# Pair sums of a product-key layer made on PE into a PSUM ring

**Profiler page.** How to read it: one execution, slowest core, us unless ns; L and a number is a source line. 1 busy time by engine, 2 the same in 40 slices (tenths; PEclk the granted TensorE clock), 3 DMA queues, 4 the chain that set the end, 5 groups by cost and what they waited for, 6 DMA issues and landing times. The chain is left out here.

```text
span 2140.9 us, 25113 instructions
## 1 busy us (share of the span) xinstructions
PE 1745.9 (82%) x9243; PEld 1348.5 (63%) x9243; DVE 1434.4 (67%) x2505; ACT 954.0 (45%) x1527; POOL 810.7 (38%) x473
## 2 busy tenths in 40 slices
PE   6996989999987456856477687984999669999998
PEld 3664646666643446755466635663888549999998
DVE  3555657767612999999999625567445586666666
ACT  2432145555435366565566412222221145666564
POOL 3710000000003758646676122101554127666765
PEclk8996999999989678878788888995999869999999
DMA  3003100000010000000000040000000201111000
GB/s 113 1 1 133 35 12 1 0 1 1 0 60 0 0 1 1 1 1 1 1 1 1 1 187 1 1 0 0 1 1 1 101 21 55 45 50 45 26 1 21
DMA packets 16186, 49.28 MB, mean 23 GB/s; under 512 B 3640, under 2 KB 4544, under 8 KB 14016
## 3 DMA queue, kind: packets, MB, share of 16 engines
q1 hardware_dynamic: 16064, 47.68, 6.3%
HBM read 46.62 MB, written 1.05 MB: 22 GB/s over the span
## 5 line engine op out<-in xcount | busy, mean ns | idle before, releaser
L1277 POOL TENSOR_TENSOR WB_sb<-SC_sb 128x2025 f32<-128x2025 f32 x36 | 191.9, 5359 | 611.4 <-ACT SC_sb L1298 560.8
L2083 DVE SCALAR_TENSOR_TENSOR x_sb<-bank,SC_late_sb,x_sb 128x256 f32<-128x256 f32 x512 | 206.3, 476 | 128.8 <-PE bank L2014 128.8
L2119 POOL TENSOR_TENSOR l_a_lo_sb<-SC_late_sb,l_a_hi_sb 128x512 fp32r<-128x512 f32 x136 | 177.3, 1306 | 64.1 <-ACT SC_late_sb L2104 64.1
L1192 PE MATMUL bank<-ident_sb,WB_sb 128*128 128x128 f32 (+1 forms) x1152 | 142.0, 288 | 38.3 <-ACT WB_sb L1325 38.3
L1192 PEld LDWEIGHTS bank<-ident_sb,WB_sb 128*128 128x128 f32 (+1 forms) x1152 | 140.2, 203 | 40.3 <-ACT WB_sb L1325 40.1
L2014 PE MATMUL bank<-l_w_hi_sb,l_a_hi_sb 128*128 128x256 f32 x544 | 153.7, 282 | 1.1 <-DVE x_sb L2078 1.1
L2014 PE MATMUL bank<-l_w_hi_sb,l_a_lo_sb 128*128 128x256 f32 x544 | 153.9, 283 | 0.0
L2014 PE MATMUL bank<-l_w_lo_sb,l_a_hi_sb 128*128 128x256 f32 x544 | 153.9, 283 | 0.0
L1277 POOL TENSOR_TENSOR SC_sb<-SC_sb 128x2025 f32<-128x2025 f32 x21 | 114.0, 5449 | 82.3 <-PE bank L1192 82.3
L2099 ACT ACTIVATE SC_late_sb<-bank 128x512 f32<-128x512 f32 x136 | 80.2, 590 | 143.1 <-PE bank L2000 143.1
L1261 DVE SCALAR_TENSOR_TENSOR WB_sb<-WB_sb,l_thr_sb,WA_sb 128x2025 f32<-128x2025 f32 x36 | 130.9, 3637 | 9.7 <-ACT WA_sb L1319 9.7
(11 more groups left out here) (387 smaller groups left out, 4547.7 us busy)
## 6 DMA issues: line engine op xcount, KB each, us to landing
WA_late_sb<-experts SPq DMA_DIRECT2D x68, 256.0 KB, 2.7
WB_sb<-l_gu SPq DMA_DIRECT2D x1, 5632.0 KB, 20.3
WB_sb<-l_dn SPq DMA_DIRECT2D x1, 3072.0 KB, 27.1
ctx_sb<-ctx SPq DMA_DIRECT2D x2, 1024.0 KB, 4.9
WB_sb<-l_w SPq DMA_DIRECT2D x2, 1024.0 KB
WA_sb<-l_wq SPq DMA_DIRECT2D x1, 2048.0 KB, 12.0
WA_sb<-l_wo SPq DMA_DIRECT2D x1, 2048.0 KB, 17.9
WB_sb<-l_up_e SPq DMA_DIRECT2D x1, 2048.0 KB, 9.8
```

The source lines that it names most:

```text
L1192: last = nc.tensor.matmul(bank[c // 4][0:m, (c % 4) * P:(c % 4 + 1) * P], ut[i % NS][:, c * P:c * P + m], k.ident[:], start=(h == 0 and c ...
L1277: nc.gpsimd.tensor_tensor(ut[i % NS].rearrange("p (a b) -> p a b", b=K_NK), sim[:, t, h, :].unsqueeze(2).to_broadcast([P, K_NK, K_NK]), si ...
L2083: last = nc.vector.scalar_tensor_tensor(k.x[:, t, :], src[:, m * D:(m + 1) * D], route[:, t, i - R_SHC:i - R_SHC + 1], k.x[:, t, :], ALU.m ...
L2119: nc.gpsimd.tensor_tensor(aT[1][:, i % R_AHEAD, ts], sq[:, g % 4, :], aT[0][:, i % R_AHEAD, ts].bitcast(F32), ALU.subtract).then_inc(a_lo_ ...
```

**Timings so far.**

| | before |
|---|---|
| median of 3 runs | 2143.19 us |
| profiled execution | 2140.9 us span |
| PE, weight loads | 1745.9 us (82%), 1348.5 us (63%) |
| DVE, ACT, POOL | 1434.4 (67%), 954.0 (45%), 810.7 us (38%) |
| PE's turning matmuls from 600 to 1240 us, all buffers | 137.8 + 13.7 + 80.5 + 8.0 + 24.7 + 2.7 us |
| first and last start of a pair sum on POOL | 674.8 and 1178.4 us |

**Reference program.**

```python
h = act(einsum('btd,cd->btc', x, W_up) + b_up)
h = einsum('btc,pc->btp', h, W_down) + b_down
sim = einsum('pbthn,hkpn->pbthk', (h @ W_q) as heads, keys)     # 2 x 8 heads x 45
scores, idx = lax.top_k(sim, 8)
all_scores = (sx[..., :, None] + sy[..., None, :])              # 8 x 8 candidates
sc, pk = lax.top_k(all_scores, 8)
z = act(einsum('btd,bthkd->bthk', h, down_embed[indices]) * softmax(sc))
out = einsum('bthk,bthkd->btd', z, up_embed[indices])
```

**Change tried.** The pair sums are made on PE: each head's 90 similarities of a tile are turned, and a matmul with a fixed 0/1 matrix of 90 x 2025 writes the sums to PSUM. PSUM is one ring of three slots of 1024 columns, used by sums, similarities, z scores and outputs, and one accumulator of 1024 columns. The work goes in groups: 8 heads over one half (1024 or 1001) of the columns, 16 groups in all. ACT takes the exponentials of a whole group from PSUM and then the SiLUs of the group before. DVE multiplies the mask, made from PSUM, by z. POOL multiplies by the exponentials for seven heads, DVE for the last. The copies of similarities, z and turned sums go from ACT to DVE. The threshold is lowered by a rounding margin.

```diff
--- before.py
+++ after.py
...
         k.nc, k.w, k.out = nc, w, out
-        k.bank = [ctx.enter_context(nc.psum_tensor(f"bank{i}", [P, 512], F32)) for i in range(8)]
+        k.psum = ctx.enter_context(nc.psum_tensor("psum", [P, 4096], F32))
+        k.bank = [k.psum[:, 512 * i:512 * (i + 1)] for i in range(8)]
...
+K_HALF = ((0, 1024), (1024, K_E - 1024))
+K_GROUPS = 2 * NT
+K_UNITS = K_GROUPS * K_NH
+K_EARLY = 3
+K_OWN = K_NH - 1
...
+def ring_places():
+
+    at = {}
+
+    def take(*job):
+        at[job] = len(at)
+
+    take("sim", 0)
+    take("simT", 0)
+    take("z", 0, 0)
+    take("z", 0, 1)
+    for h in range(K_EARLY):
+        take("s", h)
+    for g in range(K_GROUPS):
+        t, half = divmod(g, 2)
+        for h in range(K_EARLY, K_NH):
+            take("s", K_NH * g + h)
+        if t + 1 < NT:
+            if half == 0:
+                take("sim", t + 1)
+            else:
+                take("simT", t + 1)
+                take("z", t + 1, 0)
+                take("z", t + 1, 1)
+        if half == 1 and t:
+            take("out", t - 1)
+        if g + 1 < K_GROUPS:
+            for h in range(K_EARLY):
+                take("s", K_NH * (g + 1) + h)
+    take("out", NT - 1)
+    return at
+
...
+    pick = area(flat(k.ctx), 0, K_E)
+    NE = 8
+    et = area(k.WA, 0, NE, 1024)
+    zt = [area(k.WA, 8192, K_E), area(k.WB, 11008, K_E)]
+    ut = ([area(k.WB, 11008 + K_E * i, K_E) for i in (1, 2)] + [area(k.SC, K_E * i, K_E) for i in range(4)]
+          + [area(k.WB, K_E * i, K_E) for i in range(2)])
...
+    place = ring_places()
+    ring = [k.psum[:, 1024 * i:1024 * (i + 1)] for i in range(3)]
+    accP = k.psum[:, 3072:4096]
...
+            def turn_sims(t):
+                wait_ring("simT", t)
+                pe.wait_ge(ring_used, place["sim", t] + 1)
+                for h in range(K_NH):
+                    last = nc.tensor.transpose(slot("simT", t)[0:NK2, h * P:(h + 1) * P], sim[:, t % 2, h, :], k.ident[:])
+                last.then_inc(ring_full, 1)
+
+            def z_scores(t, half):
+                wait_ring("z", t, half)
+                c0, cn = K_HALF[half]
+                for j in range(0, cn, 512):
+                    m = min(512, cn - j)
+                    last = nc.tensor.matmul(slot("z", t, half)[:, j:j + m], privT[:, t * P:(t + 1) * P],
+                                            v["down_e"][:, c0 + j:c0 + j + m], start=True, stop=True)
+                last.then_inc(ring_full, 1)
+
+            def scores(u):
+                t, h, c0, cn = unit(u)
+                pe.wait_ge(ring_used, place["simT", t] + 1)
+                wait_ring("s", u)
+                for j in range(0, cn, 512):
+                    m = min(512, cn - j)
+                    last = nc.tensor.matmul(slot("s", u)[:, j:j + m], simT[0:NK2, t % 2, h, :],
+                                            pick[0:NK2, c0 + j:c0 + j + m], start=True, stop=True)
+                last.then_inc(ring_full, 1)
+
+            def accumulate(u):
+                t, h, c0, cn = unit(u)
+                if h == 0 and u:
+                    pe.wait_ge(accT_ready, 2 * (u // K_NH))
+                pe.wait_ge(silu_done, u + 1)
+                for j in range(0, cn, P):
+                    m = min(P, cn - j)
+                    last = nc.tensor.matmul(accP[0:m, j:j + P], ut[h][:, c0 + j:c0 + j + m], k.ident[:],
+                                            start=(h == 0 and j % 512 == 0), stop=(h == K_NH - 1), skip_group_check=True)
+                last.then_inc(acc_done, 1)
+
+            def output(t):
+                wait_ring("out", t)
+                pe.wait_ge(accT_ready, 4 * (t + 1))
                 for c in range(K_CH):
                     m = min(P, K_E - c * P)
-                    last = nc.tensor.matmul(bank[c // 4][0:m, (c % 4) * P:(c % 4 + 1) * P], ut[i % NS][:, c * P:c * P + m],
-                                            k.ident[:], start=(h == 0 and c % 4 == 0), stop=(h == K_NH - 1),
-                                            skip_group_check=True)
-                last.then_inc(acc_done, 1)
-
-            def output(t):
-                pe.wait_ge(accT_ready, 4 * (t + 1))
-                wait_slot(pe, o_used, t, 1)
-                for c in range(K_CH):
-                    m = min(P, K_E - c * P)
-                    last = nc.tensor.matmul(bank[6][:, 0:D], accT[0:m, c, :], v["up_e"][0:m, c, :],
+                    last = nc.tensor.matmul(slot("out", t)[:, 0:D], accT[0:m, c, :], v["up_e"][0:m, c, :],
                                             start=(c == 0), stop=(c == K_CH - 1))
-                last.then_inc(o_full, 1)
-
-            z_scores(0)
-            z_scores(1)
-            for t in range(NT):
-                for h in range(K_NH):
-                    accumulate(t * K_NH + h)
-                if t + 2 < NT:
-                    z_scores(t + 2)
-                output(t)
+                last.then_inc(ring_full, 1)
+
+            sims(0)
+            turn_sims(0)
+            wait_weights(pe, k, "l3_embeds")
+            z_scores(0, 0)
+            z_scores(0, 1)
+            pe.wait_ge(pick_ready, 1)
+            for h in range(K_EARLY):
+                scores(h)
+            for g in range(K_GROUPS):
+                t, half = divmod(g, 2)
+                u, done = K_NH * g, K_NH * (g - 1)
+                for h in range(K_EARLY, K_NH):
+                    scores(u + h)
+                if g:
+                    accumulate(done)
+                    accumulate(done + 1)
+                if t + 1 < NT:
+                    if half == 0:
+                        sims(t + 1)
+                    else:
+                        turn_sims(t + 1)
+                        z_scores(t + 1, 0)
+                        z_scores(t + 1, 1)
+                if g:
+                    accumulate(done + 2)
+                    accumulate(done + 3)
+                if half == 1 and t:
+                    output(t - 1)
+                if g:
+                    accumulate(done + 4)
+                if g + 1 < K_GROUPS:
+                    for h in range(K_EARLY):
+                        scores(u + K_NH + h)
+                if g:
+                    for h in range(5, K_NH):
+                        accumulate(done + h)
+            for h in range(K_NH):
+                accumulate(K_UNITS - K_NH + h)
+            output(NT - 1)
 
...
+            def keep_turned(t):
+                wait_full("simT", t)
+                nc.vector.tensor_copy(simT[0:NK2, t % 2, :, :].rearrange("p h n -> p (h n)"),
+                                      slot("simT", t)[0:NK2, :]).then_inc(ring_used, 1)
...
+            def keep_z(t, half):
+                wait_full("z", t, half)
+                c0, cn = K_HALF[half]
+                nc.vector.tensor_copy(zt[t % 2][:, c0:c0 + cn], slot("z", t, half)[:, 0:cn]).then_inc(ring_used, 1)
 
...
+            def masked(u):
+
+                t, h, c0, cn = unit(u)
+                wait_slot(dve, acc_done, u, 2 * K_NH)
+                if h == 0:
+                    dve.wait_ge(ring_used, place["z", t, 1] + 1)
+                dve.wait_ge(exp_done, u + 1)
+                nc.vector.scalar_tensor_tensor(ut[h][:, c0:c0 + cn], slot("s", u)[:, 0:cn], thr[:, t, h:h + 1],
+                                               zt[t % 2][:, c0:c0 + cn], ALU.is_ge, ALU.mult).then_inc(ring_used, 1)
+                if h == K_OWN:
+                    dve.wait_ge(ring_used, place["s", u] + 1)
+                    nc.vector.tensor_tensor(ut[h][:, c0:c0 + cn], ut[h][:, c0:c0 + cn], et[:, u % NE, 0:cn], ALU.mult).then_inc(own_ready, 1)
+
+            def turned(g):
+                t, half = divmod(g, 2)
+                dve.wait_ge(acc_done, K_NH * (g + 1))
+                if half == 0 and t:
+                    dve.wait_ge(ring_full, place["out", t - 1] + 1)
+                for j in range(2):
+                    nc.vector.tensor_copy(accT[:, 8 * half + 4 * j:8 * half + 4 * j + 4, :],
+                                          accP[:, 512 * j:512 * (j + 1)].rearrange("p (c n) -> p c n", n=P)).then_inc(accT_ready, 1)
...
+            keep_sims(0)
+            keep_turned(0)
             choose(0)
-            for i in range(NU):
-                t, h = divmod(i, K_NH)
-                u = ut[i % NS]
-                if h == 0:
-                    normalizer(t)
-                    dve.wait_ge(zused, 4 * (t + 1))
-                dve.wait_ge(e_ready, i + 1)
-                nc.vector.scalar_tensor_tensor(u, u, thr[:, t, h:h + 1], et[i % NE], ALU.is_ge, ALU.mult).then_inc(f_done, 1)
-                dve.wait_ge(f_done, i + 1)
-                nc.vector.tensor_tensor(u, u, zt[t % 2], ALU.mult).then_inc(u_ready, 1)
-                if h == 3 and t + 1 < NT:
-                    choose(t + 1)
-                if h == 6 and t:
+            keep_z(0, 0)
+            keep_z(0, 1)
+            for g in range(K_GROUPS):
+                t, half = divmod(g, 2)
```

(195 more changed lines are left out.)

**Estimate beforehand.** PE was to become the limit: 555 to 595 us of work plus 53 us idle, a loop of 610 to 650, about 30 outside the old 512; net 70 to 105 more, lower end taken: 2215 us, range 2150 to 2275.

**Effect.** Change in run time: +3.6%.

The kernel takes 2221.88 us (median of 4 runs, 2212.39 to 2223.21), 1.036 times the time before (95% interval 1.034 to 1.038), or 79 us more.

The account below looks back on a forecast made before the run.

Parts of the forecast that it names:

- PE takes over as the limit because of the added matmuls: In the loop, PE with the added pair sums has 555 to 595 us, against 512 us of DVE-paced loop.
- PE's work, put at 555 to 595 us for the layer: PE's total: pair sums 224 us, turning 224 to 262, outputs 56, z 28, similarities and their turning some 24.
- 224 were forecast: Pair sums added to PE: 64 heads x 8 instructions x 0.44 us = 224 us.
- A DVE-paced loop of 512 us before: Loop before the change: DVE sets the pace, 64 us for each of eight token tiles, read from POOL's sums.
- the lower end of the sum: Net loss for the kernel put at 70 to 105 us; the lower end was taken.
- 30 us put down to start and end: Of the new loop, about 30 us are the start and last tile's accumulation and output, outside the 512 us.
- PE idles 3.3 us in each group: Before accumulation in each of 16 groups, PE waits for ACT's last exponential, table change and first SiLU: 53 us in all.
- A busier PE has a higher clock: PE's granted clock rises when PE is busier; given as reason for the lower end of 70 to 105 us.
- Matmuls with 90 contraction rows might cost half: Score matmuls on PE at half cost: 112 us less, about 2105 us; a faster kernel overall had chance 0.12.
- DVE is relieved: DVE's work per tile: 16 half passes of about 1.2 to 2 us, copies and selection about 17, so 36 to 50.

**Why the prediction was right, and which terms were off.**

The main cause: the pair sums made PE the limit of this layer, and PE was not kept fed. The pace of a tile shows it. Before, it is read from the normalizers (the DVE step with which a tile's loop begins) of the second and the eighth tile; after, from the starts of two accumulations (PE's turning matmuls of a group) that lie six tiles apart:

```profile
757.78 0.21 DVE L1244 TENSOR_REDUCE l_zsum_sb<-xnT_sb 128x8 f32<-128x64 f32 x1
...
1163.71 0.21 DVE L1244 TENSOR_REDUCE l_zsum_sb<-xnT_sb 128x8 f32<-128x64 f32 x1
```

```profile
770.01 5.43 PE L1273 MATMUL psum<-ident_sb,WB_sb 128*128 128x128 f32 x32 [3.80 <-ACT WB_sb L1479]
...
1248.58 5.43 PE L1273 MATMUL psum<-ident_sb,WB_sb 128*128 128x128 f32 x32 [3.80 <-ACT WB_sb L1479]
```

A tile took 67.7 us before (55 to 60 and 77 us in turn), of which DVE was busy 66.3, and 79.8 us after. Of the 79.8, 68.5 are PE's work at full clock, as a tile takes it when PE's program is reordered so that it never waits; two waits of 3.80 us are 7.6; about 3.7 are the lower clock behind them. 12.1 us more in each of 8 tiles would be 97 us. Measured were 79, because the layer's start and end, outside this pace, became shorter, by an estimated 17 us: from the first similarities to the last residual add the layer took 585 us before and 665 after, and eight tiles of either pace leave 43 and 27 us.

- *PE takes over as the limit because of the added matmuls.* Right. With the matmuls for about half of each tile's pair sums left out the kernel fell from 2221.9 to 2144.6 us, and in an order without waits from 2141.3 to 2063.4.
- *PE's work, put at 555 to 595 us for the layer.* Slightly too much: 68.5 us a tile at full clock are 548 us for eight. The pair sums alone were busy 243 us where 224 were forecast, because most of those of the first two groups ran at half clock.
- *A DVE-paced loop of 512 us before.* That DVE set the pace was right, the length was mis-sized. It was taken from the first and last start of POOL's sums, and POOL ran ahead over nine buffers; the pace of 67.7 us a tile makes 541 us. So PE's added work, at full clock, is hardly a loss by itself: 68.5 against 67.7 us. That the lower end of the sum, 70 us more, came so near the 79 is in part luck. A loop taken 29 us too short raised the forecast; the lost clock, which the sum left out, and 30 us put down to start and end, where some 17 came off, lowered it.
- *PE idles 3.3 us in each group until ACT has done the last exponential, a table load and the first SiLU.* Right: 3.80 us 14 times, 53.2 us, and 3.71 us once before them. With only PE's order changed, so that work whose data were already there filled the wait, the kernel took 2141.3 us, the time before.
- *A busier PE has a higher clock.* Only between the waits. Behind each of the 14 waits the granted clock fell: in the stretch from 1.7 to 3.7 us after PE had started again it was 0.50, the 1.2 GHz level, or up to 0.71 on average, and the first 32 turning instructions took 5.17 to 6.74 us, mostly 5.44, instead of 3.73. With PE kept busy through the wait by matmuls of no use the kernel took 2198.9 us, 23 less: that is what the clock cost. The Trainium skill, "TensorE: Matmul & The Clock Gate", section "HAM oscillation — how this bites in real kernels", describes a kernel in which each tile's wait drops the clock, so that the next tile starts cold each time; the trace agrees, 14 times over.
- *Matmuls with 90 contraction rows might cost half*, the strongest case for a faster kernel. They don't: 20 instructions of 512 and 489 columns took 8.56 us, 0.43 each, as the 128-row ones of 512 columns did (0.44).
- *DVE is relieved*, to 36 to 50 us a tile. Right: 38.6 us in the tile from 770.0 to 849.4 us. A masked pass that reads its sums from PSUM took 1.26 us for 1001 columns while POOL was busy, and all 128 of them took 1.25 to 1.29, where one with its tensors in SBUF took 2.32 us for 2025 alone and 5.66 beside POOL. The Trainium skill, "GPSIMD Engine Reference", section "Specifications", has POOL share its SBUF interfaces with DVE and names DVE's instructions with two SBUF inputs among those that contend; the trace agrees on both sides. But this gain was on an engine that no longer set the end.

Who makes the last head's product, DVE or POOL, had no effect: with POOL making all eight the kernel took 2217.7 us (1.035 of before, against 1.036). SiLU uses a product a group later.

**What to carry over.**

When work moves off the limiting engine, add up what the receiving engine then has per tile and compare it with the old pace, measured from one tile's step to the same step some tiles later; here 68.5 against 67.7 us left nothing to gain. Where long and short tiles take turns, take in as many of the one as of the other. On a full engine each wait goes straight to the end, and here PE paid for it again in clock: put work whose data are already there between a producer's last step and the consumer of a chain through another engine. A queue that has run ahead gives a false pace when it is read by its first and last start.

**What had not been expected of the hardware.**

At the start of the loop PE was busy without a break and still held to half clock. Windows of the changed kernel, and of the kernel with PE's order changed so that it doesn't wait, in the same place with the same 28 instructions:

```profile
675.60:699.50 23.90, 23.90 (x28) 9.52 (x29) 10.22 (x10) 6.68 (x6) 13.60 (x7) 0.50 0.00 0
```

```profile
677.00:689.00 12.00, 12.00 (x28) 5.33 (x29) 9.27 (x10) 6.69 (x6) 9.70 (x5) 1.00 0.00 1
```

Both came behind an idle 1.93 us of PE. The 28 pair-sum instructions took 23.9 us at 0.50 in the one execution and 12 at 1.00 in the other; in the second kernel's execution, 20 more took 17.0 us at 0.50 behind an idle 3.88 us. Why one execution kept the clock and the other lost it stays open. The 12 us are of the size of the spread between executions of one kernel (2212 to 2223 us after the change; with the changed order four of ten at 2128 to 2132 and six at 2140 to 2143), so differences under about 15 us were not read as effects here.
